# The first level's own term moved into the dense chain, its sums and norm beside the chain during the x[src] gathers

**Profile.** How to read it: one execution, slowest core, us unless ns; L and a number is a source line. 1 busy time by engine, 2 the same in 40 slices (tenths; PEclk the granted TensorE clock), 3 DMA queues, 4 the chain that set the end, 5 groups by cost and what they waited for, 6 DMA issues and landing times.

```text
span 3193.3 us, 41332 instructions
## 1 busy us (share of the span) xinstructions
PE 2310.1 (72%) x11332; PEld 1296.4 (41%) x11332; DVE 2033.0 (64%) x4224; ACT 1390.8 (44%) x2605; POOL 2135.9 (67%) x1658
## 2 busy tenths in 40 slices
PE   0678999987767986566567885999666476666665
PEld 0233444433325875454434443444344333333332
DVE  4357888877757865555549995777779733333332
ACT  2576777755433332222224544777533233223232
POOL 6457787788810185888868885888432378888887
PEclk9899999988888998788879997999877577777777
DMA  7894222356544543344434453444256622222221
GB/s 227 252 294 112 54 54 55 70 119 135 120 91 100 120 89 74 81 95 101 97 70 116 114 118 72 104 103 102 70 141 158 154 64 59 54 54 54 54 59 25
DMA packets 598244, 325.99 MB, mean 102 GB/s; under 512 B 510673, under 2 KB 559303, under 8 KB 598020
## 3 DMA queue, kind: packets, MB, share of 16 engines
q1 hardware_dynamic: 524419, 276.68, 33.7%
q0 software_dynamic: 73600, 46.68, 8.8%
HBM read 187.96 MB, written 134.18 MB: 101 GB/s over the span
## 4 chain that ended last, share of the span: by engine, by line
POOL 44%; PE 18%; issue 16%; DMA 8%; DVE 8%; SPq 4%; ACT 2%; DVEq 0%; ACTq 0%; POOLq 0%
POOL g_row L717 34%; POOL out_rows L724 6%; PE bank L831 4%; PE bank L909 4%; DMA x_with_info<-wide 4%; POOL l_a L717 4%; PE pair L889 3%; DVE rT L1526 2%; SPq L600 1%; DMA l_b<-t_x 1%; PE bank L900 1%; PE bank L933 1%; DMA g_row<-t_x,gidx 1%; DVE ss L1452 1%; DVE x_r L1513 1%
## 5 line engine op out<-in xcount | busy, mean ns | idle before, releaser
L717 POOL DMA_INDIRECT g_row<-t_x,gidx x600 | 795.4, 1326 | 237.6 <-issue 201.8
L1142 ACT ACTIVATE hid<-pair,b_up 128x1000 f32<-128x1000 f32 x350 | 378.7, 1082 | 53.6 <-PE pair L890 51.1
L909 PE MATMUL bank<-hid,w_dn 128*64 128x500 f32 x700 | 389.3, 639 | 2.0 <-ACT hid L1142 2.0
L910 PE MATMUL bank<-hid,w_dn 128*64 128x500 f32 x700 | 389.3, 639 | 0.0
L889 PE MATMUL pair<-xT,w_top 64*128 64x500 f32 x500 | 304.1, 691 | 13.9 <-ACT hid L1142 7.3
L717 POOL DMA_INDIRECT g_row<-t_h,gidx x200 | 257.1, 1285 | 79.6 <-issue 60.7
L890 PE MATMUL pair<-xT,w_bot 64*128 64x500 f32 x500 | 304.4, 692 | 0.0
L717 POOL DMA_INDIRECT g_row<-x_with_info,src_i x200 | 259.7, 1299 | 62.3 <-issue 56.7
L724 POOL DMA_INDIRECT out_rows<-n_r,fidx x200 | 248.5, 1242 | 64.8 <-issue 60.3
L724 POOL DMA_INDIRECT x_with_info<-info_r,sidx x200 | 243.1, 1215 | 60.9 <-issue 60.9
L717 POOL DMA_INDIRECT l_a<-in_x,dst_i x88 | 116.5, 1324 | 243.2 <-PE bank L831 216.7
(11 more groups left out here) (264 smaller groups left out, 5618.5 us busy)
## 6 DMA issues: line engine op xcount, KB each, us to landing
x_in<-in_x_cols SPq DMA_DIRECT2D x100, 250.0 KB
x_with_info<-wide SPq DMA_DIRECT2D x50, 476.0 KB
wide<-in_x SPq DMA_DIRECT2D x50, 448.0 KB
out_rows<-x_r SPq DMA_DIRECT2D x100, 224.0 KB
l_k<-keep_row SPq DMA_DIRECT2D x150, 125.0 KB
t_x<-x_r SPq DMA_DIRECT2D x75, 224.0 KB
t_x<-n_r SPq DMA_DIRECT2D x150, 112.0 KB
l_a<-t_x SPq DMA_DIRECT2D x150, 112.0 KB
```

The costliest lines, as they stand in the source:

```text
L717: return g.indirect_dma_start(out=to, out_offset=None, in_=table, in_offset=bass.IndirectOffsetOnAxis(ap=index[:, tile:tile + 1], axis=0), ...
L909: T.matmul(run.down[0:D, 0:CH], w_dn[a.stage][:, 0:D], hid[a.b2][:, 0, :], start=True, stop=True)
L910: T.matmul(run.down[D:128, 0:CH], w_dn[a.stage][:, 0:D], hid[a.b2][:, 1, :], start=True, stop=True)\
L1142: A.activation(hid[a.b2][:, :, :], run.up[a.b2][:, :, 0:CH], ACT.Relu, bias=b_up[:, a.stage:a.stage + 1]).then_inc(Cn["hid"], 1)
```

**Timings so far.**

- time, median of 3: 3193.22 us
- span of the profiled execution: 3193.3 us
- PE busy (TensorE): 2310.1 us, 72%
- DVE busy (VectorE): 2033.0 us, 64%
- ACT busy (ScalarE): 1390.8 us, 44%
- POOL busy (GpSimd): 2135.9 us, 67%
- chain that ended last: POOL 44%, PE 18%, issue 16%, DMA 8%, DVE 8%
- mean DMA rate: 102 GB/s

**Computes.**

```python
x = _layernorm(x + L0(x, edge_index))          # the level that the change is about
x = _layernorm(x + L1(x, edge_index, edge_weight))
x = _layernorm(x + L2(x, src, dst))            # graph attention
x = _layernorm(x + L3(x, src, dst, edge_attr_32))
# L0:
h = relu(x @ W1 + b1) @ W2
deg = segment_sum(1, dst) + 1 ; dinv = rsqrt(deg)
out = segment_sum(h[src] * dinv[src] * dinv[dst], dst) + h * dinv * dinv + b2
```

**Change tried.** The first level's own term, h(x[dst]) times dinv squared plus x and bias, becomes 25 "own" blocks, each one unit of the chain. They stand among the first dense units (one after every second unit), read x[dst] gathered straight into g_row, and store their rows as l0_base. GpSimd now makes all 200 gathers of x[dst] first, with four buffers of 8 gathers that the chain frees. The separate stretch of level A is gone: its messages, scans (two for each 1,000 edges, on either half of the partitions), sum with l0_base and norm run in blocks of 1,000 inside the slots of a new stretch of the chain, WITH_A, from the first isolated block to the last; the message is taken from the isolated block's rows in SBUF instead of a table in DRAM. WITH_A uses the PSUM banks of the other shared stretches, with one buffer for the up product. 44 dense blocks stand ahead of the isolated ones, where 48 did, and 4 stand among them, where 2 did. What is left of the chain ahead of D runs beside C. Gathers for B no longer wait for the stores of the isolated second stage. Some products in B, G and the last level take 64 rows or columns instead of 128. Cut to its core (of the slots of TensorE and VectorE only what is there afterwards):

```diff
-DENSE_FIRST = 48
-DENSE_MIXED = 2
-BESIDE_C, BESIDE_D, BESIDE_G = 54, 74, 22
+DENSE_FIRST = 44
+DENSE_MIXED = 4
+BESIDE_D, BESIDE_G = 74, 22
+OWN_APART = 2
...
+def unit_order(order, own):
+
+    units, n, since = [], 0, 0
+
+    def place(block, stage):
+        nonlocal n
+        block.at[stage], block.place[stage] = n, len(units)
+        units.append(Unit(n, block, stage))
+        n += 1
+
+    left = list(own)
     for t in range(len(order) + 7):
         for stage, lag, apart in ((1, 4, 5), (0, 0, 0), (2, 6, 7)):
             s = t - lag
             if 0 <= s < len(order) and not (stage == 2 and order[s].iso):
                 a = order[s]
                 while stage and len(units) < a.place[stage - 1] + apart:
-                    units.append(None)
-                a.at[stage], a.place[stage] = n, len(units)
-                units.append(Unit(n, s, a, stage))
-                n += 1
+                    if left:
+                        place(left.pop(0), 0)
+                    else:
+                        units.append(None)
+                place(a, stage)
+                since += 1
+                if since % OWN_APART == 0 and left:
+                    place(left.pop(0), 0)
     return units
...
+        own_base = l_a[0:2]
+        own_dsq = l_k
...
-        IN_MAIN = TOTAL - BESIDE_C - BESIDE_D - BESIDE_G
+        IN_MAIN = ISO[0].place[0]
+        IN_A = ISO[-1].place[1] + 1
+        IN_C = TOTAL - BESIDE_D - BESIDE_G
+        assert OWN[-1].place[0] < IN_MAIN
...
+        WITH_A = Run(IN_MAIN, IN_A, *BESIDE)
+        WITH_C = Run(IN_A, IN_C, *BESIDE)
+        WITH_D = Run(IN_C, IN_C + BESIDE_D, *BESIDE)
         WITH_G = Run(WITH_D.hi, TOTAL, *BESIDE)
...
+        SLOTS_A = range(WITH_A.lo - 1, WITH_A.hi + 8)
+
+        def blocks_due(n):
+
+            return [a.b for a in ISO if a.place[0] + 3 == n]
+
+        def behind(b, lag):
+
+            b -= lag
+            return (b, b % 2, b % 4) if 0 <= b < NI else None
...
+                    if a and a.own:
+                        if a.b == 0:
+                            sp.wait_ge(s_rows, 48)
+                        if a.b >= 4:
+                            sp.wait_ge(Cn["res"], OWN[a.b - 4].at[0] + 1)
+                        for s in range(2):
+                            frm = dsq_by_tile[a.b, s].unsqueeze(0).to_broadcast([D, TC, R])
+                            to = own_dsq[a.b % 4][s * D:(s + 1) * D, :].rearrange("p (k r) -> p k r", r=R)
+                            sp.dma_start(to, frm).then_inc(Cn[f"dsq{a.b % 4}"], 16)
+                    elif a and a.stage == 0 and not a.iso:
...
+            def ld_a(b):
+
+                at_least(sp, LA["t2"], b - 3)
+                for to, frm in in_two(n_view(a_base[b % 4]), blocks(base0_d)[b]):
+                    sp.dma_start(to, frm).then_inc(A_ld[b % 4].sem, 16)
+                for s in range(2):
+                    sp.dma_start(l_k[b % 4][s * D:(s + 1) * D, :], bc(keep_d, 2 * b + s, D)).then_inc(A_ld[b % 4].sem, 16)
+
+            def st_a(b):
+                at_least(sp, LA["rows"], b + 1)
+                for to, frm in in_two(blocks(t1_d[0:E, :])[b], n_view(a_rows[b % 2])):
+                    sp.dma_start(to, frm).then_inc(A_st[b % 2].sem, 16)
+
             for r in range(2):
 
...
+            with_a = sp_chain(WITH_A)
...
-            for k in range(XD0):
-
-                if k >= 4:
-                    pool.wait_ge(P[f"xds{k % 4}"], 16 * (k // 4))
-                for i in range(TC):
-                    pick(g_all[k % 4][:, i * D:(i + 1) * D], t["x"], dst_i, k * TC + i, last_node).then_inc(P[f"pre{k % 4}"], 16)
+            for b in range(NI):
+
+                if b >= 4:
+                    pool.wait_ge(Cn["rowsT"], TURNED[OWN[b - 4].at[0]])
+                for j in range(TB):
+                    pick(g_all[b % 4][:, j * D:(j + 1) * D], t["x"], dst_i, b * TB + j, last_node).then_inc(P[f"xd{b % 4}"], 16)
...
-            for r in range(4):
-
-                pool.wait_ge(P[f"xds{r}"], 16 * len(range(r, XD0, 4)))
-
+            pool.wait_ge(Cn["rowsT"], TURNED[OWN[-1].at[0]])
...
-            pool.wait_ge(s_ones, EARLY_ONES)
-            for k in range(XD0, NC):
-
-                at_least(pool, LA["xdT"], k - 3)
-                for i in range(TC):
-                    pick(l_a[k % 4][:, i * 128:i * 128 + D], t["x"], dst_i, k * TC + i, last_node).then_inc(XD_ga[k % 4], 16)
...
-                pool.wait_ge([Cn["s0st0"], Cn["s0st1"]][r], 64 * len(range(r, NI, 2)))
+                pool.wait_ge([Cn["s0st0"], Cn["s0st1"]][r], 32 * len(range(r, NI, 2)))
+            pool.wait_ge(s_c, C_ALL)
+            all_stored(pool, A_st, NI)
+            gather_level(t1_d, B_ga, LB["msg"])
+            for r in range(2):
+
                 pool.wait_ge([Cn["s1st0"], Cn["s1st1"]][r], 96 * len(range(r, NI, 2)))
-            pool.wait_ge(s_c, C_ALL)
-            all_stored(pool, A_st)
-            gather_level(t1_d, B_ga, LB["msg"])
             all_stored(pool, B_st)
             gather_level(t2_d, C_ga, LC["msg"])
...
+                        if a.own:
+                            pe.wait_ge(P[f"xd{a.b % 4}"], (a.b // 4 + 1) * (16 * TB))
...
+            pe.wait_ge(Cn["rows"], normed_before(MAIN.hi))
+
+            def slot_a(b):
+                if c := behind(b, 1):
+                    k, p, q = c
                     at_least(pe, LA["msg"], k + 1)
+                    at_least(pe, LA["agg"], 2 * k)
                     tiles_to_cols(MT, m_r[p]).then_inc(LA["msgT"].sem, 1)
+                if c := behind(b, 2):
+                    k, p, q = c
+                    at_least(pe, LA["agg"], 2 * k + 2)
+                    at_least(pe, LA["t1"], k)
                     for i in range(TC):
                         mm = T.matmul(AT[0:R, i * 128:(i + 1) * 128], agg[p][:, i * R:(i + 1) * R], cmat[:, :],
                                       start=True, stop=True)
                     mm.then_inc(LA["aggT"].sem, 1)
 
+            with_a = chain(WITH_A)
+            for n in SLOTS_A:
+                for b in blocks_due(n):
+                    slot_a(b)
+                with_a(n)
+            for b in range(NI, NI + 5):
+                slot_a(b)
+            pe.wait_ge(Cn["rows"], normed_before(WITH_A.hi))
+            at_least(pe, LA["rows"], NI)
...
+                    if a and a.own:
+                        at_least(act, [Cn["base0"], Cn["base1"]][a.b % 2], 32 * (a.b // 2))
                         act.wait_ge(Cn["resT"], a.n + 1)
-                        A.activation(sq[a.b2][:, :], run.rows[a.b2][0:R, :], ACT.Square).then_inc(Cn["sq"], 1)
...
-                        V.scalar_tensor_tensor(rT[a.b2][:, :], run.down[:, 0:CH], b_dn[:, a.stage:a.stage + 1],
+                        product = run.down[:, 0:CH]
+                        if a.own:
+                            dve.wait_ge(Cn[f"dsq{a.b % 4}"], (a.b // 4 + 1) * 32)
+                            product = rT[a.b2][:, :]
+                            V.tensor_tensor(product, run.down[:, 0:CH], own_dsq[a.b % 4][:, :], ALU.mult).then_inc(Cn["scaled"], 1)
+                            dve.wait_ge(Cn["scaled"], a.b + 1)
+                        V.scalar_tensor_tensor(rT[a.b2][:, :], product, b_dn[:, a.stage:a.stage + 1],
                                                columns_of(a)[:, :], ALU.add, ALU.add).then_inc(Cn["res"], 1)
...
+            def slot_a(b):
+                if c := behind(b, 3):
+                    k, p, q = c
+                    at_least(dve, LA["t2"], k)
+                    at_least(dve, LA["aggT"], k + 1)
+                    V.tensor_tensor(by_half(a_v[:, :]), by_tile(AT[0:R, :]), block_scalar(d0_t[:, k * TB:(k + 1) * TB]), ALU.mult)\
+                     .then_inc(LA["t1"].sem, 1)
...
+                if c := behind(b, 3):
+                    k, p, q = c
                     at_least(dve, LA["t1"], k + 1)
+                    at_least(dve, A_ld[q], (k // 4 + 1) * 64)
+                    at_least(dve, LA["rows"], k - 1)
+                    V.tensor_tensor(a_w[p][:, :], a_v[:, :], a_base[q], ALU.add).then_inc(LA["t2"].sem, 1)
+                if c := behind(b, 0):
+                    k, p, q = c
+                    dve.wait_ge(Cn["h0b"], k + 1)
+                    dve.wait_ge(Cn["info"], k + 1)
                     at_least(dve, LA["msgT"], k - 1)
+                    V.tensor_tensor(by_tile(m_r[p][:, :]), by_half(h0_r[p][:, :]),
+                                    block_scalar(info_r[:, k * TB:(k + 1) * TB, 1]), ALU.mult).then_inc(LA["msg"].sem, 1)
...
+                if c := behind(b, 1):
+
+                    k, p, q = c
+                    at_least(dve, A_ld[q], (k // 4 + 1) * 64)
                     at_least(dve, LA["aggT"], k - 1)
+                    at_least(dve, LA["msgT"], k + 1)
+                    at_least(dve, LA["agg"], 2 * k)
+                    init = 0.0 if k == 0 else agg[(k - 1) % 2][D:128, CH - 1:CH]
```

(65 more changed lines are left out.)

378 lines of the change are left out of this document (151 added, 227 removed).

**Predicted.** VectorE was to limit the stretch beside the isolated blocks and the third level, GpSimd's gathers the second, fourth and last stages. 3193 - 94 (earlier second level) + 35 (third level) = 3134 us, 3065 to 3190 in 8 cases of 10.

**Outcome.** New time over old: 0.9858, so faster.

The changed kernel takes 3150.93 us (median of 4 runs, 3148.28 to 3156.02) beside 3194.12 us of the kernel before on the same chip: a ratio of 0.9858, with a 95% interval of 0.9836 to 0.9880. That is 43 us less where 59 were forecast; the time lies in the range of 3065 to 3190 us.

A forecast was written before the change was run, and what follows sets the result against it.

The forecast's parts named there:

- GpSimd's new order: Ahead of the scatters: 200 x[dst] gathers take 322 us plus 50 us waiting; scatters start near 385, x[src] ends near 1012.
- VectorE as the limit beside the isolated blocks: Shared stretch: 405 us of VectorE at 93% from 705 to 1140, 35 to drain; second level starts near 1175, 94 earlier.
- The third level's 12 more units: Third level: 66 chain units left instead of 54, VectorE full, about 2.9 us each: 35 us back.
- The second, fourth and last stages are set by GpSimd's gathers and stay.: Second, fourth and last stages: GpSimd's gathers set their length, so no change in time.
- The way to slower: Shared stretch: VectorE fills to 78% only, second level starts near 1255, 12 units cost 50: 3229 us; chance of slower 0.11.

**Why the prediction was right.**

The direction held, and so did the main mechanism; the gain was forecast a third too high, 59 us against 43, since one step put at nothing what costs some 20 us. The main cause of the outcome is that the first level's own stretch is gone and its work now runs beside the isolated blocks, which brings the second level's first gather from 1269.3 to 1174.1 us, 95 us earlier; 56 us of that are lost again behind it, above all 33 in the third level. This is read from the stages of the two profiles; no run put the first level's stretch back alone. Among the changes that came with it, one can be ruled out as a source of the 95 us: the second level's gathers no longer wait for the isolated blocks' second-stage stores, but the last of these were issued ahead of the first level's own last stores, and it is the latter that the gather at 1174.1 us waited for (SyncE in the kernel after; t_x<-x_r are the isolated blocks' stores, t_x<-n_r the first level's):

```profile
1157.36 0.88 SPq L624 DMA_DIRECT2D t_x<-x_r  x2
1158.28 12.79 SPq L647 DMA_DIRECT2D t_x<-n_r  x10
```

**GpSimd's new order.** The prediction put all 200 gathers of x[dst] first at 1.61 us each and 50 us of waiting for buffers, so scatters from 385 us, x[src] from 690. Measured: 377.0 and 680.2 us. The waits for the chain came to about 47 us in all, 25.4 of them in one wait until the chain had read its first own block. This term was right.

**VectorE as the limit beside the isolated blocks.** The step was 152 us of the first level's work on top of some 250 us of the chain's, at 93% busy from 705 to 1140 us, and 35 us to drain. The second level was to start at 1175 us and started at 1174.1. That VectorE is the main limit was tested: 50 operations more on it, 29 us of busy time (34 us as the sum of their durations), moved that start by 21.7 us, so about a quarter of added work still fits into its waits. The start agrees better than its terms, and that is partly luck. The first level's operations do sum to 153 us. But VectorE was busy for 422 us in the 474 and not for 405, so the chain's part was at least 269 us: two thirds of 390 us is 260 to begin with, not 250. And the last 35 us were not a drain after VectorE's work: VectorE was busy for 41.60 of the 50 us up to 1150 and 18.14 of the last 24. The prediction let x[src] end near 1012 us by GpSimd's own pace; it ended at 1061.8, since the gathers waited for buffers that VectorE frees, up to 15 us at a time. That changed nothing in the sum, which went by VectorE there.

**The third level's 12 more units.** Forecast 35 us, measured 32.6 (340.6 to 373.2 us), and with those 12 units put back ahead of the isolated blocks alone the level lasted 343.8 us and the kernel took 3120.2 us. The term was right in size. Its reason, that VectorE is full in that level, holds only in part: the 96% that it rests on are one stretch of 100 us, over the whole level VectorE was at 85% before (289.99 of 341 us) and the gathers ran at their own pace. Of the 32.6 us, 11 came in the gathers and 22 in the wait between the last of them and the next level's first (22.9 us before, 44.6 after). The price of a unit, 2.9 us of VectorE, came from no row; it measured 2.7. What the prediction did not see is that this price bought nothing: the chain finished its 44 blocks and then stood still for 52 us (640 to 692 us, no instruction on TensorE, VectorE or ScalarE) until x[src] came. The gathers of x[dst] had moved ahead of it and put x[src] off by 112 us (568.2 to 680.2), and in just that time fewer dense blocks were left to do.

**"The second, fourth and last stages are set by GpSimd's gathers and stay."** This is the step that failed. The fourth level's projection stayed (+0.4 us), but the second level took 11.1 us more, the attention sums 8.5 and the last level 3.6. In the second level the change put TensorE's small products on 64 rows or columns instead of 128, and the prediction has no term for it. The granted clock fell from 0.82 to 0.50 and TensorE's busy time rose from 194 to 312 us with the same number of instructions; an up product over the same 500 columns took 1118 ns instead of 655. GpSimd's 200 gathers took 3.6 us more, and the wait between the last of them and the third level's first one went from 18.9 to 26.5 us: the loss lies in the steps between the gathers and the stores that the next level reads, for two thirds behind the last gather. With these forms, all but the up product, put back to 128 the level lasted 346.6 us at a clock of 0.74; with only these forms made narrow in the kernel before it lasted 357.5 instead of 347.2, at 0.50 from 1300 us on, and the kernel took 1.0022 times its time (1.0008 to 1.0036). The attention sums' narrow product costs about 4 us (226.4 us when it alone was put back, 226.3 us on average in six runs with the wide form, 230.5 in seven with the narrow); the rest of the 8.5 us is within what such stages scatter by, and so are the 3.6 of the last level, which lasted 644.8 to 649.6 us with narrow products and 645.5 to 648.4 with wide ones. The sum of what was missed, 11.1 + 8.5 + 3.6 + 0.4 us in these stages, less 2.4 for the third level (32.6 instead of 35) and less 1.2 for the start of the second (95.2 us earlier instead of 94), is 20 us: the difference between the 59 forecast and the 39 of the profiled executions.

**The way to slower.** The prediction's strongest way to a slower kernel, 3229 us, was that VectorE fills to 78% only in the shared stretch. It ran at 89% over the whole of it and at 94% from 750 to 1050 us. Of its 52 us without work there, 17 lie before 750 us, where the first x[src] rows arrive, 20 between 750 and 1100, and 14 behind, where the x[src] gathers are over.

Repairing what the runs found (48 dense blocks ahead, 128 rows and columns in the second, the attention and the last level, the first level's last steps inside the chain's slots) gave 3098.0 us, a ratio of 0.9694 to the kernel before. Not settled: why the last steps' new place showed a total gain of some 11 us when only 6 are seen at the next level's start, and which of the second level's four narrow forms does most to the clock. The third level's two transposes were narrowed too and no run put them back; with 48 blocks ahead that level lasted 343.8 us beside 340.6 before, so 3 us is about the most that they can cost.

**What to carry to other kernels.**

When one engine's queue is put in another order, go through the list of the others for the time that this opens: here 52 us without work stood two stages ahead of the place where 12 units were paid for at 2.7 us each. A stage that is paced by gathers can still get longer when the latency of its small products grows, so a "smaller" operand has to be checked by the granted clock and the stage's length, not by its column count: in the second level it cost 11 us, in the last level, with the clock at 0.76 in either form, nothing that can be seen. Measure a rearrangement by the first operation of each stage: the net of 39 us hid a gain of 95 and losses of 56.

**What the hardware showed unexpectedly.**

A TensorE that is busy in every window can stay at 1.2 GHz. In the kernel before with only the second level's operands made narrow, the windows from 1300 to 1600 us show 50.00 us busy of 50 at a granted clock of 0.50, with one window at 0.64 between them and the stretch at 0.90 to 1.00 ahead; with 128 rows and columns and the same number of instructions the average was 0.82 at 194 us of 328 busy. The wider form was the faster one: 226 us of TensorE instead of 312 in the kernel after. (Busy is modelled for pipelined matmuls, so 50 of 50 does not say that the array itself was full.) Narrow products alone do not decide it: the last level's products were narrowed too, and its granted clock is 0.76 in both kernels.

The Trainium skill, page "TensorE: Matmul & The Clock Gate", section "What's actually happening", says that the clock's two states, 1.2 and 2.4 GHz, are set by how busy the engine has recently been. The two levels agree with the windows here. The profile's busy share can't be put in for the page's "busy", though: here the stretch with the higher share had the lower clock, and part of that share comes from the low clock itself, as the up product's 1118 ns for the same 500 columns show. What else sets the level in these stretches is open.
